# Two cross-attention layers: a copy of layer 0's G moved from ScalarE to VectorE for three batches, two fill products, and two reordered VectorE steps

## The chip, the cores and the metric

The kernel runs on one core of one Trainium2 chip. The metric is the device time of one execution in microseconds (us). Before the change the median of three runs is 77.65 us (77.62 to 78.21).

The core has five engines that run side by side, each with an instruction queue of its own that is worked off in order: PE (TensorE, matrix products; its weight loads are listed as PEld), VectorE (DVE in the rows), ScalarE (ACT), GpSimd (POOL) and SyncE (SP, which here only starts DMAs). An engine waits on semaphores that other engines or DMAs raise.

## The reference, cut to what matters

Two attention layers run over eight batches. The output of the first, normalized, is the query of the second; both take their keys and values from the same context.

```python
# layer 0: x (8, 256, 128), ctx (8, 512, 64); softmax over the 256 queries (axis 1)
q = x @ Wq + bq;  k = ctx @ Wk + bk;  v = ctx @ Wv + bv
w = softmax((q @ k.T) / sqrt(128), axis=1)
h = w @ v + x
x = (h - mean(h)) * rsqrt(var(h) + 1e-6) * gamma + beta
# layer 1: softmax over the 512 keys
Q = x @ Wq1 + bq1;  K = ctx @ Wk1 + bk1;  V = ctx @ Wv1 + bv1
out = x + (softmax(Q @ K.T / sqrt(128)) @ V) @ Wo + bo
```

## The kernel before, in words

Keys are never formed. For each batch the product G = (scale Wk Wq^T) x^T, of 64 rows and two bias rows, is made (`mm_g0`, L382; `mm_g1` in layer 1, L432), and the scores are context times G. To keep float32 accuracy while the scores run on float32r operands, both factors are split in a rounded high part and the rest. For batches 1 to 7 of layer 0:

- ScalarE rounds G into rows 0 to 96 of `g0_hh` (`round_g0`, L611).
- VectorE writes the rest of G to `g0_lq` (`low_g0`, L747).
- ScalarE copies the rounded 64 rows once more, to rows 64 to 127 of `g0_hh` (`repeat_g0`, L663). PE waits for this through the semaphore `g0_ready`.
- PE makes the scores of a batch in two halves of 256 keys each (`mm_s0(b, 0)` and `mm_s0(b, 1)`, L411 and L412).
- VectorE takes the maximum over the queries for a half (`max0(b, h)`, L759), ScalarE the exponentials and their sums (`exp0(b, h)`, L619 and L621), VectorE the reciprocal of the sums (`invert_z0`, L766), GpSimd divides the context by them (`divide_ctx`, L273), and PE multiplies (`mm_rT`, L511; VectorE copies the result out in `copy_rT`, L849) and projects (`mm_y`, L523).

The context gets the same split: VectorE rounds it (`round_cT_h1`, L843, for the batches 0 to 5 only), ScalarE makes a second copy (`round_cT_hl`, L659), and GpSimd computes the rest (`low_cT`, L264), all ahead of the scores of their batch. After `mm_y` VectorE adds x (`add_x`, L786) and takes the statistics (`variance`, L774 and L777), GpSimd derives the inverse deviation (`invert_std`, L283 to L289), VectorE and ScalarE normalize one half each (`norm`, L834 and L654), PE transposes (`mm_ynT`, L425), and layer 1 begins: G of layer 1 is rounded on ScalarE (L631), its rest made on VectorE (`low_g1`, L752), its high rows repeated on VectorE (`repeat_g1`, L853), and the scores, exponentials, transposes (L459) and products (L477, L535) follow.

Nothing is planned by a program: the order on each engine is written out by hand as a loop over i in which a step of batch b stands at i = b plus a fixed offset. So up to six batches are under way at once, in different stages. On VectorE the order within one i, as far as it matters here, is: `variance(i-4)`, `repeat_g1(i-6)`, `copy_rT(i-3)`, `norm(i-5)`, `max0(i-1, 0)`, `invert_z0(i-2, 1)`, `low_g0(i)`, at i = 3 also `scale_weights` (L731, L732), `max0(i-1, 1)`, `add_x(i-3)`, `invert_z0(i-1, 0)`, `low_g1(i-5)`, `round_cT_h1(i+1)`. On ScalarE it is: `round_g0(i+3)`, `exp0(i+2, 0)`, `repeat_g0(i+3)`, `exp0(i+2, 1)`, `round_cT_hl(i+4)`. On GpSimd: `divide_ctx(i, 0)`, `invert_std(i-2)`, `divide_ctx(i, 1)`, `low_cT(i+2)`.

PE starts with products of zeros that nobody reads (`keep_busy`, L347): WARM[0] = 10 of them at the start, WARM[1] = 1 after the first two weight products, WARM[2] = 1 after G of batch 0. Nearly all input loads are started by SyncE, in the order of the batches, and the change touches none of them.

Of the kernel before, what the change touches and what calls it, by code (L numbers as in the profile page):

```python
# [24 lines left out]
F32 = mybir.dt.float32  # L25
# [7 lines left out]
M, L = 512, 64  # L33
# [19 lines left out]
B_WO1 = B_BV1 + L  # L53
B_GAMMA, B_BETA = B_WO1 + E, B_WO1 + E + 1
B_COLS = B_BETA + 1
WARM = (10, 1, 1)
EARLY = 6
FP = 1

# [3 lines left out]
def build(nc, xT, xr, ctxT, ctx, packA, packB, wv0, residual, out):  # L63
    es = ExitStack()
    with es:
        def sb(name, shape, dt=F32):
            return es.enter_context(nc.sbuf_tensor(name, shape, dt))
# [4 lines left out]
        def sem(name):  # L72
            return es.enter_context(nc.semaphore(name))
# [29 lines left out]
        g0_hh = sb("g0_hh", [2 * L, 2, T], F32R)  # L103
# [80 lines left out]
        def two(name):  # L184
            return [sem(f"{name}_{h}") for h in range(2)]
# [3 lines left out]
        cT_ready = sem("cT_ready")  # L189

        g0_f_ready = sem("g0_f_ready")
        g0_mm, g0_h, g0_l, g0_ready = sem("g0_mm"), sem("g0_h"), sem("g0_l"), sem("g0_ready")
        s0_mm, nmax0_ready, w0_ready = two("s0_mm"), two("nmax0_ready"), two("w0_ready")
        rz0_ready, ctxz_ready = two("rz0_ready"), two("ctxz_ready")
# [14 lines left out]
        def load_of(b):  # L209
            return next(n for n, (lo, hi) in enumerate(LOADS) if lo <= b < hi)  # L210
# [130 lines left out]
        def _(pe):  # L341
            t = nc.tensor

            def keep_busy(products, place):

                for _ in range(products):
                    t.matmul(place, warm[:, 0:P], warm[:, :], start=True, stop=True)  # L347

            pe.wait_ge(warm_ready, 1)
            keep_busy(WARM[0], pwarm)  # L350

# [3 lines left out]
            t.matmul(pbg0, pa[:, A_WKT0:A_WKT0 + R], pa[:, A_BQ0:A_BQ0 + 1], start=True, stop=True).then_inc(prep_mm, 1)  # L355
            keep_busy(WARM[1], pwarm)

# [15 lines left out]
            def mm_g0(b):  # L373
# [9 lines left out]
                if b == 0:  # L383
                    keep_busy(WARM[2], pwarm)

            def mm_s0(b, h):
                if b >= 1:
                    pe.wait_ge(w0_ready[h], b)
                if b < FP:
                    pe.wait_ge(g0_f_ready, b + 1)  # L390
                    pe.wait_ge(cT_in[load_of(b)], 16)
                    if b == 0:
                        pe.wait_ge(bias_rows, 1)
                    for c in range(2 * h, 2 * h + 2):
                        last = t.matmul(S0[:, c], ctxT_sb[:, b * M + c * P:b * M + (c + 1) * P], g0_f[:, :], start=True, stop=True)
                    last.then_inc(s0_mm[h], 1)
                    return
                pe.wait_ge(g0_ready, b + 1 - FP)
                if b == 1:
                    pe.wait_ge(bias_rows, 2)  # L400
                if b == 3:
                    pe.wait_ge(bias_rows_late, 2)
                pe.wait_ge(cT_ready, b + 1)
                if b < EARLY:
                    pe.wait_ge(cT_ra, b)
                    pe.wait_ge(cT_r1, b + 1)
                else:
                    pe.wait_ge(cT_hl_cast[load_of(b)], 16)
                    pe.wait_ge(cT_h1_cast[load_of(b)], 16)
                for c in range(2 * h, 2 * h + 2):  # L410
                    t.matmul(S0[:, c], cT_hl[:, b, c * P:(c + 1) * P], g0_hh[:, b % 2], start=True, stop=False)  # L411
                    last = t.matmul(S0[:, c], cT_h1[:, b, c * P:(c + 1) * P], g0_lq[:, b % 2], start=False, stop=True)  # L412
                last.then_inc(s0_mm[h], 1)
# [173 lines left out]
        def _(act):  # L587
# [7 lines left out]
            def copy_weights():  # L595
                act.wait_ge(prep_mm, 4)
                a.activation(Wvo[0:L], pWvo, ACT.Copy).then_inc(prep_act, 1)
                a.activation(Wvo[L:2 * L], pWvo, ACT.Copy).then_inc(prep_act, 1)
# [58 lines left out]
            def round_cT_hl(b):  # L657
                act.wait_ge(cT_in[load_of(b)], 16)
                a.activation(cT_hl[L:2 * L, b], ctxT_sb[0:L, b * M:(b + 1) * M], ACT.Copy).then_inc(cT_ra, 1)  # L659

            def repeat_g0(b):
                act.wait_ge(g0_l, b + 1 - FP)
                a.activation(g0_hh[L:2 * L, b % 2], g0_hh[0:L, b % 2].bitcast(F32), ACT.Copy).then_inc(g0_ready, 1)  # L663
# [19 lines left out]
            def if_batch(step, b, *half):  # L683
                if 0 <= b < B:
                    step(b, *half)

            for i in range(-3, B + 4):
                if_batch(norm, i - 2, 1)
                if i == 2:
                    copy_weights()  # L690
                if_batch(round_g0, i + 3)
                if i == -2:
                    round_cT_hl(1)
                    repeat_g0(1)
                if_batch(copy_r1T, i - 5)
                if_batch(copy_w1T, i - 4)
                if_batch(copy_ynT, i - 2)
                if_batch(exp0, i + 2, 0)
                if_batch(exp1, i - 3, 1)
                if_batch(round_g1, i - 2)  # L700
                if_batch(exp1, i - 3, 0)
                if i + 3 > 1:
                    if_batch(repeat_g0, i + 3)
                if_batch(exp0, i + 2, 1)
                if 2 <= i + 4 < EARLY:
                    round_cT_hl(i + 4)
# [6 lines left out]
        def _(dve):  # L713
            v = nc.vector
# [14 lines left out]
            def scale_weights():  # L729
                dve.wait_ge(prep_mm, 3)  # L730
                v.tensor_tensor(bq1b[:, :], pbq1, pb[:, B_BQ1:B_BQ1 + 1], ALU.add).then_inc(prep_dve, 1)  # L731
                v.tensor_scalar(W1[:, :], pW1, pb[:, B_GAMMA:B_GAMMA + 1], SCALE, ALU.mult, ALU.mult).then_inc(prep_dve, 1)  # L732

            def scale_bias():
                dve.wait_ge(prep_mm, 5)
                v.tensor_scalar(bg[:, 1:2], pbg1, SCALE, None, ALU.mult).then_inc(prep_dve, 1)
                v.tensor_scalar(bg_high[:, 1:2], pbg1, high_g[:, :], SCALE, ALU.mult, ALU.mult).then_inc(prep_dve, 1)

            def add_bias_rows():
                dve.wait_ge(shift_bc_ready, 1)  # L740
                v.tensor_tensor(bias_bc[0:L], pbias, shift_bc[0:L], ALU.add).then_inc(prep_dve, 1)
                v.tensor_tensor(bias_bc[L:2 * L], pbias, shift_bc[L:2 * L], ALU.add).then_inc(prep_dve, 1)
# [94 lines left out]
            def round_cT_hl(b):  # L837
                dve.wait_ge(cT_in[load_of(b)], 16)
                v.tensor_copy(cT_hl[L:2 * L, b], ctxT_sb[0:L, b * M:(b + 1) * M]).then_inc(cT_r, 1)

            def round_cT_h1(b):
                dve.wait_ge(cT_in[load_of(b)], 16)
                v.tensor_copy(cT_h1[0:L, b], ctxT_sb[0:L, b * M:(b + 1) * M]).then_inc(cT_r1, 1)  # L843

            def copy_rT(b):
                dve.wait_ge(rT_mm[1], b + 1)
                if b >= 2:
                    dve.wait_ge(y_mm, b - 1)
                v.tensor_copy(rT[:, b % 2], RT).then_inc(rT_ready, 1)  # L849
# [5 lines left out]
            def if_early(step, b):  # L855

                if 0 <= b < EARLY:
                    step(b)

            def if_batch(step, b, *half):  # L860
                if 0 <= b < B:
                    step(b, *half)

            for i in range(-1, B + 6):
                if_batch(variance, i - 4)
                if_batch(repeat_g1, i - 6)
                if i == 5:
                    scale_bias()
                if_batch(copy_rT, i - 3)
                if_batch(norm, i - 5, 0)  # L870
                if_batch(invert_z1, i - 7)
                if_batch(max0, i - 1, 0)
                if_batch(copy_w1T, i - 7)
                if_batch(invert_z0, i - 2, 1)
                if_batch(max1, i - 6, 1)
                if i < B + 5:
                    if_batch(write_out, i - 8)
                if i > 1:
                    if_batch(low_g0, i)
                if i == 3:  # L880
                    scale_weights()
                if_batch(max1, i - 6, 0)
                if i == B + 5:
                    write_out(5)
                if_batch(max0, i - 1, 1)
                if i == -1:
                    round_cT_hl(0)
                if_batch(add_x, i - 3)
                if_batch(invert_z0, i - 1, 0)
                if_batch(low_g1, i - 5)  # L890
                if i == 5:
                    add_bias_rows()
                if_early(round_cT_h1, i + 1)
                if i == 0:
                    low_g0(1)
            copy_w1T(7)
# [51 lines left out]
```

## Time and profile before

| | before |
|---|---|
| median of 3 runs | 77.65 us (77.62 to 78.21) |
| profiled execution, its own time | 77.79 us |
| its span, first to last instruction | 76.0 us |
| PE busy | 70.2 us (92%) |
| VectorE busy | 60.1 us (79%) |
| ScalarE busy | 55.8 us (73%) |
| GpSimd busy | 44.1 us (58%) |

The profile is one execution, and its times are counted from the start of the span. What lies around the span is 77.79 - 76.0 = 1.79 us. A busy PE is not PE at its peak: ends of matrix products are modelled. An instruction's row shows its start, its length, engine, line, what it writes and reads, and in brackets, where the engine stood idle before it, for how long and what released it. An instruction may begin a little before the row of the one ahead of it ends. The chain of waits is followed back from the last instruction; its rows are in order of time.

### The profile page before, as it was taken

What the parts mean: (1) busy time and instruction counts of PE and PEld (TensorE: products, weight loads), DVE (VectorE), ACT (ScalarE), POOL (GpSimd) and SP (SyncE); (2) the same over time, 40 slices, a digit from 0 to 9 for tenths busy, and PEclk for the clock granted to TensorE, in tenths of its full rate; (3) what the DMA queues carried; (4) which work ended last, traced back from release to release, by engine and by line L of the source; (5) the groups of instructions that cost most, each with busy time, mean ns of one, the idle gap of its engine ahead of it and who ended that gap; (6) DMA issues with size and microseconds to landing.
All of it is one profiled execution on the core that took longest, in us unless ns stands there. A gap on an engine that the chain in (4) does not pass through costs nothing.

```text
span 76.0 us, 1717 instructions
## 1 busy us (share of the span) xinstructions
PE 70.2 (92%) x432; PEld 51.6 (68%) x432; DVE 60.1 (79%) x180; ACT 55.8 (73%) x161; POOL 44.1 (58%) x84
## 2 busy tenths in 40 slices
PE   4999699999979989999999999999997999999970
PEld 3858465969648749698479857956964859486940
DVE  4458759499998999999959995975979878797640
ACT  3326999999999958999995985673376595939420
POOL 5948358477989868986981827536533770510200
DMA  0988899999632050000000020020020020100222
GB/s 11 239 236 255 211 263 330 226 270 292 230 73 82 6 132 4 0 0 0 9 0 0 0 69 0 0 73 1 9 63 6 0 73 0 47 22 0 69 76 70
DMA packets 5943, 6.55 MB, mean 86 GB/s; under 512 B 621, under 2 KB 4526, under 8 KB 5934
## 3 DMA queue, kind: packets, MB, share of 16 engines
q1 hardware_dynamic: 5550, 5.72, 27.2%
q0 software_dynamic: 160, 0.52, 2.8%
q10 hardware_dynamic: 224, 0.20, 1.0%
q8 instruction: 4, 0.07, 0.3%
q14 instruction: 5, 0.04, 0.2%
HBM read 5.39 MB, written 1.05 MB: 85 GB/s over the span
## 4 chain that ended last, share of the span: by engine, by line
PE 71%; DVE 9%; ACT 7%; issue 4%; DMA 4%; SPq 1%; DVEq 0%
PE WT L511 12%; PE WT L459 9%; PE bank L477 7%; PE S L445 6%; PE S L446 5%; PE WT L523 5%; PE bank L382 4%; PE bank L432 4%; DMA xT_sb<-in_xT 4%; PE bank L535 4%; PE S L411 3%; PE S L412 3%; PE bank L425 3%; ACT w L619 2%; DVE stats L774 2%
## 5 line engine op out<-in xcount | busy, mean ns | idle before, releaser
L511 PE MATMUL WT<-w,ctxz 128*65 128x256 f32 x64 | 15.3, 381 | 0.0
L759 DVE TENSOR_REDUCE nmax<-S 128x2 f32<-128x512 f32 x16 | 10.9, 684 | 1.4 <-PE S L412 1.2
L511 PEld LDWEIGHTS WT<-w,ctxz 128*65 128x65 f32 x64 | 8.5, 137 | 5.2 <-issue 1.2
L273 POOL TENSOR_TENSOR ctxz<-ctx_sb,rz 128x130 f32<-128x130 f32 x16 | 6.8, 423 | 8.3 <-DVE rz L766 8.1
L646 ACT ACTIVATE w1T<-WT 128x512 f32<-128x512 f32 x8 | 4.8, 596 | 8.6 <-PE WT L459 8.6
L792 DVE TENSOR_REDUCE nmax<-S 128x1 f32<-128x512 f32 x16 | 10.8, 677 | 0.2 <-PE S L446 0.2
L639 ACT ACTIVATE w<-S,nmax 128x512 f32<-128x512 f32 x16 | 11.0, 687 | 0.0
L264 POOL TENSOR_TENSOR cT_hl<-ctxT_sb,cT_h 64x512 fp32r<-64x512 f32 x8 | 10.1, 1267 | 1.5 <-DVE cT_h L843 1.5
L302 POOL TENSOR_TENSOR x1b<-x1g,bias_bc 128x256 f32<-128x256 f32 x8 | 5.8, 728 | 8.8 <-DVE o_sb L815 8.5
L459 PE MATMUL WT<-ident,w 128*128 128x128 f32 x64 | 9.7, 276 | 0.0
L459 PEld LDWEIGHTS WT<-ident,w 128*128 128x128 f32 x64 | 7.6, 140 | 3.0 <-issue 1.5
L411 PE MATMUL S<-g_hh,cT_hl 128*128 128x256 f32 x28 | 8.7, 333 | 0.9 <-ACT w L621 0.7
L445 PE MATMUL S<-cT_hl,g_hh 128*128 128x512 f32 x16 | 7.8, 486 | 0.7 <-DVE g_hh L853 0.7
L619 ACT ACTIVATE w<-S,nmax 128x256 f32<-128x256 f32 x16 | 7.5, 472 | 0.4 <-DVE nmax L759 0.2
L621 ACT ACTIVATE w<-S,nmax 128x256 f32<-128x256 f32 x16 | 7.5, 471 | 0.0
L412 PE MATMUL S<-g_lq,cT_h 97*128 97x256 f32 x28 | 7.4, 283 | 0.0
L411 PEld LDWEIGHTS S<-g_hh,cT_hl 128*128 128x128 f32 x28 | 5.3, 190 | 2.2 <-ACT w L621 2.0
L477 PE MATMUL bank<-w1T,ctx_sb 128*64 128x256 f32 x48 | 6.5, 391 | 0.0
L446 PE MATMUL S<-cT_h,g_lq 97*128 97x512 f32 x16 | 6.4, 398 | 0.0
L805 DVE COPY w1T<-WT 128x512 f32<-128x512 f32 x8 | 5.4, 676 | 0.8 <-PE WT L459 0.8
L298 POOL TENSOR_TENSOR x1g<-yn,res_sb 128x256 f32<-128x256 f32 x8 | 5.9, 738 | 0.0
L286 POOL TENSOR_TENSOR rstd<-var_eps,halves 128x2 f32<-128x2 f32 x8 | 5.9, 736 | 0.0
(99 smaller groups left out, 160.1 us busy)
## 6 DMA issues: line engine op xcount, KB each, us to landing
out<-o_sb SPq DMA_DIRECT2D x7, 128.0 KB, 1.8
ctx_sb<-in_ctx SPq DMA_DIRECT2D x4, 130.0 KB, 3.8
ctx_sb<-in_ctx SPq DMA_DIRECT2D x2, 260.0 KB, 6.9
xT_sb<-in_xT SPq DMA_DIRECT2D x4, 128.0 KB, 3.4
x_sb<-in_xr SPq DMA_DIRECT2D x4, 128.0 KB, 3.7
xT_sb<-in_xT SPq DMA_DIRECT2D x2, 256.0 KB, 5.9
ctxT_sb<-in_ctxT SPq DMA_DIRECT2D x2, 256.0 KB, 6.2
x_sb<-in_xr SPq DMA_DIRECT2D x2, 256.0 KB, 7.0
```

Of the source, the lines that this page charges most:

```text
L264: pool.tensor_tensor(cT_hl[0:L, b], ctxT_sb[0:L, b * M:(b + 1) * M], cT_h1[0:L, b].bitcast(F32), ALU.subtract).then_inc(cT_ready, 1)
L411: t.matmul(S0[:, c], cT_hl[:, b, c * P:(c + 1) * P], g0_hh[:, b % 2], start=True, stop=False)
L412: last = t.matmul(S0[:, c], cT_h1[:, b, c * P:(c + 1) * P], g0_lq[:, b % 2], start=False, stop=True)
L445: t.matmul(S1[:, n], g1_hh[:, b % 2, n * P:(n + 1) * P], cT_hl[:, b], start=True, stop=False)
L446: t.matmul(S1[:, n], g1_lq[:, b % 2, n * P:(n + 1) * P], cT_h1[:, b], start=False, stop=True).then_inc(s1_mm[n], 1)
L459: last = t.transpose(WT[:, n, c], w1[:, b % 2, n, c * P:(c + 1) * P], ident[:, :])
L477: last = t.matmul((R1T_5 if b == 5 else R1T)[half], ctx_sb[:, b, c, 0:L], w1T[:, b % 2, c], start=(c < 2), stop=(c >= 2))
L511: last = t.matmul(RT, ctxz[:, b % 2, c], w0[:, b % 2, c], start=(c == 0), stop=(c == NM - 1))
L619: a.activation(w0[:, b % 2, 2 * h], S0[:, 2 * h], ACT.Exp, bias=nmax0[:, b % 2, 2 * h:2 * h + 1], accum_out=z0[:, b % 2, 2 * h:2 * h + 1])
L639: a.activation(w1[:, b % 2, n], S1[:, n], ACT.Exp, bias=nmax1[:, b % 2, n:n + 1], accum_out=z1[:, b % 2, n:n + 1]).then_inc(w1_ready[n], 1)
L759: v.tensor_reduce(nmax0[:, b % 2, 2 * h:2 * h + 2], S0[:, 2 * h:2 * h + 2], AX.X, ALU.max, negate=True).then_inc(nmax0_ready[h], 1)
L792: v.tensor_reduce(nmax1[:, b % 2, n:n + 1], S1[:, n], AX.X, ALU.max, negate=True).then_inc(nmax1_ready[n], 1)
```

## The change

- **Copy moved.** For batches 2, 3 and 4 of layer 0 the repeat of G's rounded rows leaves ScalarE's queue and stands on VectorE's right behind `low_g0` of the same batch, ahead of `max0(b-1, 1)`. It raises a new semaphore `g0_early`, and PE's `mm_s0` waits on that for these batches. Batch 1 and batches 5 to 7 stay on ScalarE.
- **Fill products.** WARM[1] goes from 1 to 3.
- **Statistics.** `repeat_g1(i-6)` stands ahead of `variance(i-4)` instead of behind it, in every i.
- **One cast.** `round_cT_h1(5)` stands at i = 4 right behind the new copy instead of at the end of that i.

```diff
-WARM = (10, 1, 1)
+WARM = (10, 3, 1)
...
+        g0_early = sem("g0_early")
...
-                pe.wait_ge(g0_ready, b + 1 - FP)
+                if 2 <= b < 5:
+                    pe.wait_ge(g0_early, b - 1)
+                else:
+                    pe.wait_ge(g0_ready, 1 if b == 1 else b - 3)
...
-                if i + 3 > 1:
+                if i + 3 >= 5:
                     if_batch(repeat_g0, i + 3)
...
+            def repeat_g0(b):
+                dve.wait_ge(g0_l, b + 1 - FP)
+                v.tensor_copy(g0_hh[L:2 * L, b % 2], g0_hh[0:L, b % 2].bitcast(F32)).then_inc(g0_early, 1)
...
             for i in range(-1, B + 6):
+                if_batch(repeat_g1, i - 6)
                 if_batch(variance, i - 4)
-                if_batch(repeat_g1, i - 6)
...
                 if i > 1:
                     if_batch(low_g0, i)
+                if 2 <= i < 5:
+                    repeat_g0(i)
+                if i == 4:
+                    round_cT_h1(5)
...
-                if_early(round_cT_h1, i + 1)
+                if i < 4:
+                    if_early(round_cT_h1, i + 1)
```

## Rows read from the trace of the kernel before

**Rows 1.** Stretches: bounds and length, each engine's busy us (instructions), granted clock, DMA.
```profile
10.00:20.00 10.00, 9.67 (x60) 7.63 (x60) 8.15 (x26) 9.66 (x31) 6.63 (x13) 1.00 1.03 287
20.10:25.30 5.20, 4.61 (x29) 3.46 (x28) 4.71 (x18) 4.98 (x17) 4.86 (x10) 1.00 0.26 67
28.30:55.90 27.60, 27.60 (x179) 21.11 (x180) 24.17 (x75) 21.50 (x65) 17.87 (x37) 1.00 0.04 11
```

**Rows 2.** Chain of waits: start us, length us, engine, tile, line.
```profile
28.28 0.40 PE bank L425 x2
...
57.42 0.47 DVE stats L774 x2
...
58.14 0.30 DVE g_hh L853
```

**Rows 3.** Timeline, four engines, around batch 2's copy: start, length, instruction.
```profile
11.24 1.27 POOL L264 TENSOR_TENSOR cT_hl<-ctxT_sb,cT_h 64x512 fp32r<-64x512 f32 x1
11.40 0.49 DVE L747 SCALAR_TENSOR_TENSOR g_lq<-bank,bg,g_hh 97x256 fp32r<-97x256 f32 x1 [0.59 <-ACT g_hh L611]
11.80 0.68 DVE L759 TENSOR_REDUCE nmax<-S 128x2 f32<-128x512 f32 x1
...
12.30 0.41 ACT L663 ACTIVATE g_hh<-g_hh 64x256 fp32r<-64x256 f32 x1
...
12.74 0.47 ACT L619 ACTIVATE w<-S,nmax 128x256 f32<-128x256 f32 x1
...
12.81 0.36 PE L411 MATMUL S<-g_hh,cT_hl 128*128 128x256 f32 x1 [0.16 <-ACT g_hh L663]
```

**Rows 4.** Lines L853 and L843: lengths in ns min/median/max, first and last start; then timeline.
```profile
L853 DVE CAST g_hh<-g_hh x8: 286/288/290, 27.2 to 66.8; 64x256 fp32r<-64x256 f32 x8
...
L843 DVE CAST cT_h<-ctxT_sb x6: 398/409/1059, 4.8 to 20.3; 64x512 fp32r<-64x512 f32 x6
...
19.63 1.27 POOL L264 TENSOR_TENSOR cT_hl<-ctxT_sb,cT_h 64x512 fp32r<-64x512 f32 x1
...
20.34 0.85 DVE L843 CAST cT_h<-ctxT_sb 64x512 fp32r<-64x512 f32 x1
```

**Rows 5.** Timeline, VectorE, GpSimd and ScalarE, around batch 3's copy.
```profile
13.57 0.69 DVE L759 TENSOR_REDUCE nmax<-S 128x2 f32<-128x512 f32 x1 [0.37 <-PE S L412]
...
14.78 1.27 POOL L264 TENSOR_TENSOR cT_hl<-ctxT_sb,cT_h 64x512 fp32r<-64x512 f32 x1
...
15.04 0.48 DVE L747 SCALAR_TENSOR_TENSOR g_lq<-bank,bg,g_hh 97x256 fp32r<-97x256 f32 x1 [0.70 <-ACT g_hh L611]
15.44 0.15 DVE L731 TENSOR_TENSOR bq1b<-S,pb 128x1 f32<-128x1 f32 x1
...
15.73 0.68 DVE L759 TENSOR_REDUCE nmax<-S 128x2 f32<-128x512 f32 x1
...
16.45 0.47 ACT L619 ACTIVATE w<-S,nmax 128x256 f32<-128x256 f32 x1
```

**Rows 6.** Timeline, VectorE, GpSimd and ScalarE, around batch 4's copy.
```profile
18.75 0.48 DVE L747 SCALAR_TENSOR_TENSOR g_lq<-bank,bg,g_hh 97x256 fp32r<-97x256 f32 x1
19.11 0.20 POOL L289 TENSOR_TENSOR shift<-nmean,rstd 128x2 f32<-128x2 f32 x1
19.27 0.40 POOL L273 TENSOR_TENSOR ctxz<-ctx_sb,rz 128x130 f32<-128x130 f32 x1
19.33 0.69 DVE L759 TENSOR_REDUCE nmax<-S 128x2 f32<-128x512 f32 x1
...
20.16 0.47 ACT L619 ACTIVATE w<-S,nmax 128x256 f32<-128x256 f32 x1
```

**Rows 7.** Timeline: first normalization of batch 1; PE behind layer 1's copy of batch 5.
```profile
27.85 0.33 DVE L834 TENSOR_SCALAR yn<-y,mv,rstd 128x128 f32<-128x128 f32 x1
...
58.48 0.50 PE L445 MATMUL S<-cT_hl,g_hh 128*128 128x512 f32 x1 [0.50 <-DVE g_hh L853]
```

**Rows 8.** Timeline, PE, the start.
```profile
1.05 2.31 PE L347 MATMUL S<-warm 128*128 128x256 bf16 x10 [1.05 <-DVE warm L717]
...
4.20 1.17 PE L382 MATMUL bank<-xT_sb,W 128*97 128x256 f32 x2
...
8.08 0.60 PE L382 MATMUL bank<-xT_sb,W 128*97 128x256 f32 x2
```

## The prediction

> **What bounds the kernel now.** I read the busy time by stretches first, then the chain of waits in order of time, then each engine's timeline where the chain leaves PE. From 28.3 to 55.9 us PE is busy for all of 27.60 us, while VectorE has 24.17 and ScalarE 21.50 [rows 1]. What reaches PE later at 28 us is therefore later at the end, and nothing in between gives it back. Before that stretch ScalarE is the fullest, 9.66 of 10 us from 10 to 20 and 4.98 of 5.20 from 20.1 to 25.3; VectorE and GpSimd are not far behind [rows 1]. There the two depend on each other in turn: ScalarE rounds G, VectorE makes the rest of G and then the maximum of the other half, and ScalarE's next exponentials wait for that maximum. The chain enters the full stretch of PE at 28.28 with the transposes of batch 1 [rows 2], which wait for VectorE's normalization, over at 27.85 + 0.33 = 28.18 [rows 7]. Behind the stretch, the chain leaves PE once more: statistics at 57.42, repeat of layer 1's G at 58.14 [rows 2], and PE stands idle for 0.50 us until 58.48 for it [rows 7].
>
> **The copy.** ScalarE loses three copies of 0.41 us [rows 3], VectorE gains three of 0.288 us, the length of the same copy in layer 1 [rows 4]. What counts is what stands behind them. On VectorE that is the maximum that the next exponentials wait for.
>
> A row speaks against the short length. The cast of the context takes about 0.41 us in most of its six cases and up to 1.059 in two [rows 4]. In the one at 20.34 GpSimd's subtraction had begun at 19.63 and ended at 20.90; the cast ended at 20.34 + 0.85 = 21.19, that is 0.29 behind it [rows 4]. So VectorE's cast stands still while GpSimd works, and needs 0.29 from then on, 0.11 less than undisturbed. The Trainium skill, "SBUF — State Buffer", section "Who interferes with whom", names the mechanism: a copy or cast of VectorE in a mode with two ports and a GpSimd instruction exclude each other for a whole instruction, and whichever comes first keeps the other out. By that rule the case without blocking, below, has no chance; the rows give it a small one, since the new copy is half as wide as the cast.
>
> Batch 2: the rest of G is ready at 11.40 + 0.49 = 11.89, in the middle of GpSimd's subtraction, which lasts to 11.24 + 1.27 = 12.51 [rows 3]. The copy then ends at 12.51 + (0.29 - 0.11) = 12.69. ScalarE's ended at 12.30 + 0.41 = 12.71, and PE began at 12.81 [rows 3]: nothing gained there. The maximum moves from 11.80 to 12.69 and ends 0.68 later, at 13.37; with the 0.04 us between a maximum's end (15.73 + 0.68 = 16.41) and its exponentials at 16.45 [rows 5], these start at 13.41 instead of 12.74 [rows 3], 0.67 late. The place freed on ScalarE is spent waiting.
>
> Batch 3: the rest of G follows ScalarE [rows 5], so it ends at 15.04 + 0.48 + 0.67 = 16.19. GpSimd's subtraction is later too, but by less: VectorE's 0.89 is reduced by the 0.37 that it waited for PE at 13.57 [rows 5], leaving 0.52, so it runs from 15.30 to 16.57. The copy ends at 16.57 + 0.18 = 16.75. Two small steps take 15.73 - 15.44 = 0.29 [rows 5]; the maximum starts at 17.04 less an overlap of some 0.04, say 17.0, instead of 15.73, and the exponentials come 1.27 late.
>
> Batch 4: both engines are now about 1.27 late, so I count in the old times. The rest of G ends at 19.23, while GpSimd's last small step runs to 19.31, its division from 19.27 [rows 6] and its subtraction from 19.63 to 20.90 [rows 4]. If the two take turns, the copy ends at about 19.52, the division at 19.9, the cast of batch 5 at 20.2. The maximum starts there instead of at 19.33, ends 0.68 later at 20.88, and the exponentials start at 20.92 instead of 20.16 [rows 6], another 0.76. Sum 1.27 + 0.76 = 2.03 us. Bounds: unblocked at batch 4, 19.52 + 0.33 for the cast, which gives 1.68; with GpSimd keeping its turn through the subtraction, 20.90 + 0.18 + 0.33 = 21.4, end 22.1, which gives 1.27 + 1.96 = 3.23. I take 2.0, turns, as the row that is nearest (the cast at 20.34 ran as soon as GpSimd's instruction was over).
>
> From 20.1 ScalarE is nearly without a pause (4.98 of 5.20), so these 2.0 us pass through the rounding of layer 1's first G to VectorE's `low_g1(0)` and on to the normalization of batch 1, and PE's 28.28 becomes about 30.3. PE's scores, which could start as soon as the copies are there, don't set this. The moved cast shortens the end of i = 4, where it was blocked for 0.85, but `max0(3, 1)` now stands behind it; that is in the sum. GpSimd's `low_cT(5)`, its reader, is queued later, behind batch 3's divisions; no DMA is moved.
>
> **Repeat ahead of statistics.** The copy at 58.14 starts at 57.42 instead, 0.72 earlier. PE waited 0.50 for it, and that is what can go; PE is free from 58.48 - 0.50 = 57.98, just behind the earlier copy's end, so I take 0.45. Between 28 and 56 us it is hidden by PE. At batch 0 it helps the first scores, but the transposes behind them wait for the normalization, which comes after both steps in either order. The price, statistics 0.29 later, falls on GpSimd's standard deviation, which VectorE reads one round later; without that cover it costs up to 0.29 for a batch. Bounds: 0 and 0.50.
>
> **Fill products.** Two more. The first ten take 2.31 us, at most 0.23 each [rows 8]. PE now waits until 4.20 for the load of x; the third fill ends about 0.2 behind that. The first G of batch 0 takes 1.17 us for its pair, that of batch 2 0.60 [rows 8]: PE runs at the lower of its two levels (1.2 against 2.4 GHz) when it starts and at the higher by 8 us, where the granted clock stays at 1.00 in the later stretches [rows 1]. If the fills bring the higher level forward to here, two such pairs save at most 2 x 0.57 = 1.14, net 0.7. No row shows that they do; I take +0.15, bounds +0.2 and -0.7. The Trainium skill, "TensorE: Matmul & The Clock Gate", "Part 1: The HAM clock gate", says that the moment of the rise differs from run to run and that fitting a count of cold products is not worth while; by that the term would be +0.2 at worst and the sum the same.
>
> **Sum** on the profiled execution: 77.79 + 2.03 - 0.45 + 0.15 = 79.5 us. That execution lies 0.14 above the median of 77.65; against the median the forecast is 79.35 us.
>
> **Rivals.**
> (a) Faster: ScalarE is the bound of 10 to 25 us, its 9.66 of 10 speak for that, and VectorE has 1.85 us idle there [rows 1] in which the copies fit. Then three copies leave the path, 3 x 0.41 = 1.23: 77.65 - 1.23 - 0.45 + 0.15 = 76.1. It decides at the exponentials of batch 1's second half: they must start ahead of 12.74. Against it: their maximum was over only at 11.80 + 0.68 = 12.48, so even a copy of no length saves 0.22 of the 0.41. Chance 0.16.
> (b) No blocking: each copy costs its length. Exponentials start 0.08, 0.38 and, with the cast, 0.8 late; 77.65 + 0.8 - 0.45 + 0.15 = 78.15. For it: the copy is short. Against: the row at 20.34. Chance 0.15.
> (c) GpSimd keeps the port at batch 4: 3.23 in place of 2.03, 80.55. For it: GpSimd's division and subtraction follow each other without a gap [rows 4, 6]. Chance 0.14.
> (d) Forecast, but the fills bring the higher clock forward: 79.35 - 0.85 = 78.5. Chance 0.11.
> The forecast keeps 0.44. That the change does not do what it says can hardly be: the copies stand in one queue or the other.
>
> **Numbers.** About 1% of 77.65 is what can be told from no change, so the borders are 76.87 and 78.43. Slower: the forecast, (c) and half of (d), which lies at the border, 0.63. Within: (b) and the other half of (d), 0.21. Faster: (a), 0.16. The range from 77.6 to 80.6 leaves out (a) alone and takes in (b) with the statistics' whole gain or the clock's part, and (c). The slower cases' own range is 78.4 to 80.6.
>
> **What would show it.** The copy of batch 2 on VectorE lasting 0.8 us with its end right behind GpSimd's subtraction; the first exponentials of batch 1's second half at about 13.4; PE's transposes of batch 1 at about 30; no idle PE ahead of the scores of batch 5 in layer 1. The forecast is wrong if the copies take 0.29, if ScalarE has no pause ahead of the second halves of batches 1 to 3, or if the pair of the first G takes 0.6 us.

## The result and the profile after

The changed kernel takes 79.25 us (median of 6 runs) against 77.65 us. The ratio is 1.0172, with a 95% interval from 1.0139 to 1.0204: slower, as forecast. Between the medians lie 1.60 us, by the ratio 0.0172 x 77.65 = 1.34; the forecast had 1.70. Some executions of every kernel here come out a few per cent slower than the rest; the ratios leave them out, so ratios are what the comparisons below rest on. The profiled execution took 79.34 us with a span of 77.5, against 77.79 and 76.0.

The timeline of VectorE, GpSimd, ScalarE and PE around batch 2's copy, in the form of [rows 3] (start, length, instruction, idle time and releaser):

```profile
11.27 1.26 POOL L265 TENSOR_TENSOR cT_hl<-ctxT_sb,cT_h 64x512 fp32r<-64x512 f32 x1
11.43 0.48 DVE L751 SCALAR_TENSOR_TENSOR g_lq<-bank,bg,g_hh 97x256 fp32r<-97x256 f32 x1 [0.60 <-ACT g_hh L615]
11.95 0.74 DVE L851 CAST g_hh<-g_hh 64x256 fp32r<-64x256 f32 x1
12.72 0.69 DVE L763 TENSOR_REDUCE nmax<-S 128x2 f32<-128x512 f32 x1
...
12.79 0.36 PE L415 MATMUL S<-g_hh,cT_hl 128*128 128x256 f32 x1
...
13.45 0.47 ACT L623 ACTIVATE w<-S,nmax 128x256 f32<-128x256 f32 x1 [1.14 <-DVE nmax L763]
```

The copy on VectorE begins at 11.95 and ends at 12.69, just behind GpSimd's subtraction (11.27 + 1.26 = 12.53). PE's scores begin at 12.79, where they began at 12.81 [rows 3]; the maximum begins at 12.72 instead of 11.80, and ScalarE, free since about 12.3, stands idle for 1.14 us. That is the whole change in small: a copy that nobody needed earlier was put in front of a maximum that ScalarE did need. Batch 3 and batch 4, to be held against [rows 5, 6]:

```profile
15.24 1.27 POOL L265 TENSOR_TENSOR cT_hl<-ctxT_sb,cT_h 64x512 fp32r<-64x512 f32 x1
16.26 0.40 DVE L851 CAST g_hh<-g_hh 64x256 fp32r<-64x256 f32 x1
16.99 0.68 DVE L763 TENSOR_REDUCE nmax<-S 128x2 f32<-128x512 f32 x1
17.71 0.47 ACT L623 ACTIVATE w<-S,nmax 128x256 f32<-128x256 f32 x1 [1.09 <-DVE nmax L763]
...
20.37 0.20 POOL L290 TENSOR_TENSOR shift<-nmean,rstd 128x2 f32<-128x2 f32 x1
20.52 0.29 DVE L851 CAST g_hh<-g_hh 64x256 fp32r<-64x256 f32 x1
20.53 0.54 POOL L274 TENSOR_TENSOR ctxz<-ctx_sb,rz 128x130 f32<-128x130 f32 x1
20.84 0.51 DVE L847 CAST cT_h<-ctxT_sb 64x512 fp32r<-64x512 f32 x1
21.03 1.44 POOL L265 TENSOR_TENSOR cT_hl<-ctxT_sb,cT_h 64x512 fp32r<-64x512 f32 x1
21.28 0.67 DVE L763 TENSOR_REDUCE nmax<-S 128x2 f32<-128x512 f32 x1
21.98 0.47 ACT L623 ACTIVATE w<-S,nmax 128x256 f32<-128x256 f32 x1 [1.02 <-DVE nmax L763]
```

At batch 3 ScalarE is 17.71 - 16.45 = 1.26 us late, at batch 4 21.98 - 20.16 = 1.82, with an idle wait for the maximum each time. At batch 4 VectorE and GpSimd take turns: VectorE's copy (0.29) comes first, GpSimd's division takes 0.54 instead of 0.40, VectorE's cast 0.51, GpSimd's subtraction 1.44 instead of 1.27. Of these 1.82 us, 1.79 are still there where ScalarE copies batch 0's transposed rows (L669, then L673), but 1.48 where PE makes layer 1's first G from them (L432, then L436). Before and after:

```profile
23.33 0.38 ACT L669 ACTIVATE ynT<-bank 128x256 f32<-128x256 f32 x1
24.06 0.60 PE L432 MATMUL bank<-ynT,W 128*97 128x256 f32 x2
```

```profile
25.12 0.37 ACT L673 ACTIVATE ynT<-bank 128x256 f32<-128x256 f32 x1
25.54 0.67 PE L436 MATMUL bank<-ynT,W 128*97 128x256 f32 x2
```

In the kernel before, the copy was over at 23.71, and PE, still at scores of layer 0, took it up only at 24.06; in the changed kernel it is over at 25.49 and taken up at 25.54. The normalization of batch 1 and the transposes that wait for it then come 1.60 us late: 29.45 against 27.85 [rows 7], and 29.84 against 28.24 in the timeline ([rows 2] has 28.28, as the chain starts a step where the one before it ends). Of the next two fences the second is from the chain of waits:

```profile
29.45 0.33 DVE L838 TENSOR_SCALAR yn<-y,mv,rstd 128x128 f32<-128x128 f32 x1
```

```profile
29.84 0.44 PE bank L429 x2
...
62.39 0.28 issue
62.67 1.08 PE bank L481 x8
...
74.15 0.88 PE bank L505 x4
```

From there PE is without a pause to 62.39, where before it was so to 57.98; the row of the stretch from 30 to 57 us says so (columns as in [rows 1]), with 27.00 us busy of 27.00:

```profile
30.00:57.00 27.00, 27.00 (x174) 20.38 (x174) 24.03 (x73) 20.95 (x64) 17.43 (x36) 1.00 0.04 11
```

What entered that stretch 1.60 us late left it 1.69 us late, as the transposes at its end show, the first row from before, the second from after:

```profile
57.33 0.66 PE L459 MATMUL WT<-ident,w 128*128 128x128 f32 x4
...
59.02 0.66 PE L463 MATMUL WT<-ident,w 128*128 128x128 f32 x4
```

Behind it the reordered repeat of layer 1's G shows:

```profile
59.23 0.29 DVE L861 CAST g_hh<-g_hh 64x256 fp32r<-64x256 f32 x1
59.57 0.51 PE L449 MATMUL S<-cT_hl,g_hh 128*128 128x512 f32 x1
...
61.70 0.60 DVE L819 SCALAR_TENSOR_TENSOR o_sb<-bank,rz,x1b 128x128 f32<-128x128 f32 x2
62.67 1.08 PE L481 MATMUL bank<-w1T,ctx_sb 128*64 128x256 f32 x8 [0.28 <-issue]
63.30 0.74 POOL L299 TENSOR_TENSOR x1g<-yn,res_sb 128x256 f32<-128x256 f32 x1
63.61 0.57 DVE L861 CAST g_hh<-g_hh 64x256 fp32r<-64x256 f32 x1
```

PE's idle 0.50 us ahead of batch 5's scores [rows 7] is gone: they begin 59.57 - 58.48 = 1.09 late where the transposes just ahead of them were 1.69 late, a gain of 0.60 (the idle time, and some 0.1 by which the row now begins ahead of the end of the one before it). But 3 us on, PE waits 0.28 us in front of L481. In the program these products wait for VectorE's output of batch 3, which ends at 61.70 + 0.60 = 62.30. The profile calls the time "issue" and does not show the 0.37 us from that end to the products, so that this is the cause is read from the program. VectorE could not bring the output forward with PE: it is at work for 3.52 of the 3.59 us from 58.71 to 62.30, and its maximum ahead of the output is as late as the stretch was, 1.70 us, before and after:

```profile
59.41 0.67 DVE L792 TENSOR_REDUCE nmax<-S 128x1 f32<-128x512 f32 x1
...
61.11 0.69 DVE L796 TENSOR_REDUCE nmax<-S 128x1 f32<-128x512 f32 x1
```

And the next repeat, at 63.61, takes 0.57 us: GpSimd has started an instruction of 0.74 at 63.30. At the end 1.45 us are left (74.15 against 72.70 for the same products), so the repeat's net gain is 1.69 - 1.45 = 0.24 in these two executions.

### The profile page after: what moved, and what is told of

It reads as the page before. It is cut to its first block, busy times and chain, and to the rows that moved or that the text cites. A ratio compares the mean times of both kernels' runs of the same rounds, so it can differ in the third digit from the quotient of the medians.

```text
span 77.5 us, 1721 instructions
## 1 busy us (share of the span) xinstructions
PE 70.4 (91%) x434; PEld 51.7 (67%) x434; DVE 62.0 (80%) x183; ACT 54.4 (70%) x158; POOL 43.7 (56%) x84
## 4 chain that ended last, share of the span: by engine, by line
PE 65%; DVE 14%; ACT 12%; issue 5%; DVEq 0%
PE WT L463 10%; PE WT L515 9%; PE bank L481 8%; PE S L449 5%; PE S L450 5%; DVE nmax L763 4%; PE S L348 4%; PE bank L436 4%; PE bank L539 3%; PE WT L527 3%; PE bank L383 3%; ACT w L623 3%; DVE g_lq L751 3%; ACT w L625 2%; ACT cT_hl L663 2%
## 5 line engine op out<-in xcount | busy, mean ns | idle before, releaser
L481 PE MATMUL bank<-w1T,ctx_sb 128*64 128x256 f32 x48 | 6.5, 391 | 0.3 <-issue 0.3
L284 POOL TENSOR_SCALAR var_eps<-mv 128x2 f32<-128x2 f32 x8 | 1.6, 197 | 8.3 <-DVE mv L781 8.2
L527 PE MATMUL WT<-wv_sb,rT 65*128 65x128 f32 x32 | 5.1, 280 | 1.1 <-DVE rT L857 1.1
```

The costliest lines, as they stand in the source:

```text
L481: last = t.matmul((R1T_5 if b == 5 else R1T)[half], ctx_sb[:, b, c, 0:L], w1T[:, b % 2, c], start=(c < 2), stop=(c >= 2))
```

## The experiments

Theory A: a copy or cast within VectorE's SBUF stands still while GpSimd works, the maximum queued behind it makes ScalarE wait, and as both engines are full up to 28 us nothing makes up for it. Against it stood: the order on VectorE alone (B), the other edits (C), VectorE's total of work wherever the copy stands (D).

**The copy alone**

```diff
-WARM = (10, 3, 1)
+WARM = (10, 1, 1)
...
+                if_batch(variance, i - 4)
                 if_batch(repeat_g1, i - 6)
-                if_batch(variance, i - 4)
...
-                if i == 4:
-                    round_cT_h1(5)
...
-                if i < 4:
-                    if_early(round_cT_h1, i + 1)
+                if_early(round_cT_h1, i + 1)
```
(against the changed kernel)

> The copy for batches 2 to 4 moved to VectorE, nothing else of the change. Theory A (the copy stands still behind GpSimd's subtraction, and the maximum queued behind it makes ScalarE wait): the whole price is here, 78.9 to 79.4 us; batch 2's copy lasts about 0.74 us and the first exponentials of batch 1's second half start at 13.4. Rival B (order on VectorE alone, each copy costs 0.29): about 78.3 us. Rival C (the price is that of the other three edits): 77.65 us, as before.

Measured: ratio to the kernel before 1.0189 (1.0165 to 1.0214), 79.0 us. The copies last 0.76, 0.40 and 0.55 us, and ScalarE's idle waits are 1.16, 1.09 and 0.87:

```profile
11.66 0.76 DVE L851 CAST g_hh<-g_hh 64x256 fp32r<-64x256 f32 x1
...
13.17 0.47 ACT L623 ACTIVATE w<-S,nmax 128x256 f32<-128x256 f32 x1 [1.16 <-DVE nmax L763]
...
17.43 0.47 ACT L623 ACTIVATE w<-S,nmax 128x256 f32<-128x256 f32 x1 [1.09 <-DVE nmax L763]
...
21.55 0.47 ACT L623 ACTIVATE w<-S,nmax 128x256 f32<-128x256 f32 x1 [0.87 <-DVE nmax L763]
```

The whole price is the copy's, within the intervals; B's 78.3 and C's 77.65 fall. The start at 13.17 instead of 13.4 belongs to this execution: all of it runs 0.29 us earlier from the first products of G on (the rest of batch 2's G begins at 11.14, not 11.43).

**The rest without the copy.** The changed kernel with PE's wait, ScalarE's condition and VectorE's copy put back as before.

```diff
-                if 2 <= b < 5:
-                    pe.wait_ge(g0_early, b - 1)
-                else:
-                    pe.wait_ge(g0_ready, 1 if b == 1 else b - 3)
+                pe.wait_ge(g0_ready, b + 1 - FP)
...
-                if i + 3 >= 5:
+                if i + 3 > 1:
...
-                if 2 <= i < 5:
-                    repeat_g0(i)
```

> The fills, the repeat of layer 1's G ahead of the statistics and the moved cast; the copy for batches 2 to 4 stays on ScalarE. Theory A: near the kernel before, 77.4 to 77.9 us (fills +0.05, the swap -0.1 to -0.45, the cast 0 to +0.3). Rival C: about 79.2 us, as the changed kernel.

Measured: 1.002 (0.9978 to 1.0062), no difference that can be told. C falls from the other side too.

**The copy made from PSUM.** It writes the same rounded rows, but reads G in PSUM, so that it has no tensor to read from SBUF.

```diff
-                v.tensor_copy(g0_hh[L:2 * L, b % 2], g0_hh[0:L, b % 2].bitcast(F32)).then_inc(g0_early, 1)
+                v.tensor_scalar(g0_hh[L:2 * L, b % 2], G0[0:L], bg[0:L, 0:1], None, ALU.add).then_inc(g0_early, 1)
```

> The changed kernel, but VectorE's copy makes the rounded rows again from G in PSUM (bias added) instead of copying them within SBUF; place, waits and count stay. Theory A: the copies no longer stand still, batch 2's lasts about 0.4 us instead of 0.74, the exponentials of batch 1's second half start at about 13.1 instead of 13.45, and the time lies between, 78.3 to 78.9 us. If the copy's length is not due to GpSimd: 79.2 us, and 0.7 us for the copy at batch 2 again.

Measured: 1.0404 (1.0355 to 1.0453), 80.6 us, far above what either expected. The timeline shows why, and it is the theory's own mechanism in another place:

```profile
11.67 1.26 POOL L265 TENSOR_TENSOR cT_hl<-ctxT_sb,cT_h 64x512 fp32r<-64x512 f32 x1
12.35 0.48 DVE L851 TENSOR_SCALAR g_hh<-bank,bg 64x256 fp32r<-64x256 f32 x1
...
21.10 1.26 POOL L265 TENSOR_TENSOR cT_hl<-ctxT_sb,cT_h 64x512 fp32r<-64x512 f32 x1
21.25 1.40 DVE L847 CAST cT_h<-ctxT_sb 64x512 fp32r<-64x512 f32 x1
22.57 0.67 DVE L763 TENSOR_REDUCE nmax<-S 128x2 f32<-128x512 f32 x1
...
23.28 0.47 ACT L623 ACTIVATE w<-S,nmax 128x256 f32<-128x256 f32 x1 [2.10 <-DVE nmax L763]
```

Batch 2's copy now takes 0.48 us in the middle of GpSimd's subtraction (11.67 to 12.93) and does not wait for it. This is another instruction, so its length is not that of the copy within SBUF; that one's own length is the 0.29 of [rows 4], and not the 0.74 of the changed kernel. But at batch 4 the longer copy brings the cast of batch 5 to 21.25, 0.15 behind the start of GpSimd's next subtraction; the cast lasts 1.40 us, until 0.29 behind that instruction's end at 22.36, and ScalarE stands idle for 2.10. The Trainium skill, "SBUF — State Buffer", section "Who interferes with whom", says that, between a VectorE instruction in a mode with two ports, which a cast can enter, and GpSimd, the one that starts first keeps the other out for its whole instruction; this pair of rows agrees (0.15 us decided over 1.0). It also says that a VectorE instruction with at most one input in SBUF, outside the modes with two ports, does not contend; the 0.48 us of the copy from PSUM agree.

**The same with the cast back in its old place**

```diff
-                if i == 4:
-                    round_cT_h1(5)
...
-                if i < 4:
-                    if_early(round_cT_h1, i + 1)
+                if_early(round_cT_h1, i + 1)
```
(against the run before)

> The run with the copy made from PSUM, and the cast of batch 5 back at the end of its i. Theory A (in that run the cast met GpSimd's subtraction, stood still 1.0 us and held up the maximum of batch 3's second half): the maximum starts about 1.3 us earlier against the run before, and the time falls from 80.6 to 79.2 to 79.7 us. Rival: PSUM reads of the copy hold PE or ScalarE up; then the time stays at about 80.5 us.

Measured: 1.0125 (1.0091 to 1.0159). The maximum begins at 21.26 instead of 22.57, the 1.3 us forecast, and the cast lasts 0.40:

```profile
21.26 0.69 DVE L763 TENSOR_REDUCE nmax<-S 128x2 f32<-128x512 f32 x1
...
22.27 0.40 DVE L847 CAST cT_h<-ctxT_sb 64x512 fp32r<-64x512 f32 x1
```

The two profiled executions stand 1.3 us apart in span (78.8 and 77.5), which agrees. The median, 78.65 us, fell by 1.97, more than forecast; the profiled execution, at 79.36 us, was the slowest of its five. Where the others gained the further 0.7 no trace shows; in the profiled one the first products of G begin at 5.49, after 0.92 us of waiting for the load of x, where the changed kernel's begin at 4.36. Against the copy alone (1.0189), with the copies in the same places, the copies that do not stand still cost 1.0125, though each takes 0.48 instead of an undisturbed 0.29. So standing still makes about a third of the price of 1.89%, and the rest comes with the work ahead of the maximum. What three undisturbed copies of 0.29 us would cost was not run.

**The copy behind the maximum**

```diff
-                if 2 <= i < 5:
-                    repeat_g0(i)
...
                 if_batch(max0, i - 1, 1)
+                if 2 <= i < 5:
+                    repeat_g0(i)
```
(against the changed kernel)

> The changed kernel with VectorE's copy behind the maximum of batch b-1's second half instead of ahead of it. Theory A (what counts is what is queued behind the copy): ScalarE no longer waits there, the exponentials of batch 1's second half start at about 12.5, PE's scores of batch 2 at about 12.8 as before, and the time falls to 77.6 to 78.3 us, batch 4's copy still standing still behind GpSimd. Rival D (VectorE's total of added work sets the time, wherever the copy stands): 79 us or more.

Measured: 1.0087 (1.0049 to 1.0124), 78.2 us: half of the price is gone by the order alone, so D falls as the main cause. ScalarE's wait at batch 2 shrinks from 1.14 to 0.24, and batch 2's copy, placed where GpSimd's subtraction is just over, takes 0.29. Batch 4's does not:

```profile
12.26 0.29 DVE L851 CAST g_hh<-g_hh 64x256 fp32r<-64x256 f32 x1
...
12.26 0.47 ACT L623 ACTIVATE w<-S,nmax 128x256 f32<-128x256 f32 x1 [0.24 <-DVE nmax L763]
...
19.95 1.26 POOL L265 TENSOR_TENSOR cT_hl<-ctxT_sb,cT_h 64x512 fp32r<-64x512 f32 x1
20.20 1.16 DVE L851 CAST g_hh<-g_hh 64x256 fp32r<-64x256 f32 x1
```

It stands still behind a subtraction begun at 19.95, until 0.15 us behind its end at 21.21.

**Batch 2's copy alone; batches 2 and 3 behind the maximum.** The first is the copy alone with its three ranges cut to batch 2; the second has them cut to 2 and 3 and the copy behind `max0(i - 1, 1)`. The count of `g0_ready` that PE waits for in the later batches is fitted to this (b - 1 and b - 2 in place of b - 3).

```diff
-                if 2 <= b < 5:
+                if 2 <= b < 3:
...
-                if i + 3 >= 5:
+                if i + 3 >= 3:
...
-                if 2 <= i < 5:
+                if 2 <= i < 3:
```

> Only batch 2's copy on VectorE, ahead of the maximum, nothing else changed. Theory A (batch 2's block makes ScalarE 0.67 us late, and ScalarE has no slack behind it): 78.1 to 78.4 us, +0.5 to +0.7. Rival: the block is absorbed and the price comes at batches 3 and 4: below 77.9 us.

> Batches 2 and 3 only, the copy behind the maximum, nothing else changed. Theory A: ScalarE gains about 0.2 us at batch 2 and as much at batch 3, VectorE pays 0.3 us each for what stands behind, batch 4 is as before: 77.2 to 77.8 us. If VectorE's total of work sets the time: 78.2 us.

Measured: 1.0056 (1.0024 to 1.0088), that is 0.56% of 77.65 or 0.43 us for batch 2's block alone, a little under what was expected; and 1.0024 (0.9993 to 1.0056), no difference, for the two copies behind the maximum. The second shows that taking these copies off ScalarE gains nothing even where they stand behind the maximum: its saved 0.41 us for each turn into waits for the maximum, 0.24 us at batch 2 and 0.53 at batch 3.

```profile
12.59 0.47 ACT L623 ACTIVATE w<-S,nmax 128x256 f32<-128x256 f32 x1 [0.24 <-DVE nmax L763]
...
16.30 0.47 ACT L623 ACTIVATE w<-S,nmax 128x256 f32<-128x256 f32 x1 [0.53 <-DVE nmax L763]
```

**The reordered repeat alone; the fills alone.** The kernel before with the two lines of `repeat_g1` and `variance` swapped, and the kernel before with WARM = (10, 3, 1).

```diff
+                if_batch(repeat_g1, i - 6)
                 if_batch(variance, i - 4)
-                if_batch(repeat_g1, i - 6)
```

```diff
-WARM = (10, 1, 1)
+WARM = (10, 3, 1)
```

> Only the repeat of layer 1's G ahead of the statistics. By the prediction's term: -0.45 us, 77.2 us. By the changed kernel's trace, where a wait of 0.28 us stands in front of the products of batch 4 in layer 1 instead: -0.1 to -0.25 us, 77.4 to 77.55 us.

> Only the two further fill products. By the prediction's term and its bounds: +0.15 us, from -0.7 to +0.2. By the traces so far, where the first pair of G takes 0.75 to 1.17 us with and without the fills: no change that can be told, 77.5 to 77.8 us.

Measured for the repeat: 0.9988 (0.9965 to 1.0011), no difference that can be told (0.1 us by the ratio), with the same new wait of 0.28 us and the same blocked repeat (0.57) as in the changed kernel:

```profile
60.80 1.08 PE L478 MATMUL bank<-w1T,ctx_sb 128*64 128x256 f32 x8 [0.28 <-issue]
...
61.74 0.57 DVE L858 CAST g_hh<-g_hh 64x256 fp32r<-64x256 f32 x1
```

And 1.0002 (0.9970 to 1.0034) for the fills: nothing.

**Relief in both engines.** The trace from 20 to 25 us suggested a version of its own: take the blocked cast of batch 5 out of VectorE's chain (to behind `low_g0(5)`), then also ScalarE's copies of the folded weights out of the same stretch, then the reordered repeat as well.

```diff
                 if i > 1:
                     if_batch(low_g0, i)
+                if i == 5:
+                    round_cT_h1(5)
...
-                if_early(round_cT_h1, i + 1)
+                if i != 4:
+                    if_early(round_cT_h1, i + 1)
...
-                if i == 2:
-                    copy_weights()
...
                 if 2 <= i + 4 < EARLY:
                     round_cT_hl(i + 4)
+                if i == 2:
+                    copy_weights()
```

> The kernel before, with the cast of batch 5 behind the rest of batch 5's G instead of at the end of the i before; nothing else changed. Theory A (from 20 to 25 us ScalarE is as full as VectorE, so freeing VectorE of a blocked cast alone gives nothing): 77.5 to 77.7 us. Rival: VectorE alone sets the time there, then the 0.76 us of the chain come back in part, 77.1 us or less.

> As the run with the cast later, and ScalarE's two copies of the folded weights (0.53 us) stand behind the exponentials of batch 4 instead of ahead of the rounding of batch 5. Theory A: both engines are relieved in the same stretch, layer 1 starts 0.3 to 0.5 us earlier, 77.2 to 77.4 us. Rival: 77.65 us, if PE sets the time there already.

> As the run before it in this call, and the repeat of layer 1's G ahead of the statistics. Theory A: the gains add up, 77.0 to 77.3 us, faster than the kernel before. Rival: 77.6 us or more.

Measured: 0.9968 (0.9921 to 1.0015), 0.9955 (0.9908 to 1.0001) and 0.9968 (0.9920 to 1.0016). All three lean to faster by 0.3 to 0.5%, but the interval of each takes in no change, so whether one of them beats the kernel before stays open. By the ratios they are at 77.4, 77.3 and 77.4 us: the first lies between what its two theories gave, the second in the range expected, and the third misses its 77.0 to 77.3. The gains of the last two edits do not add up in a way that could be told.

## Why the prediction was right, and where it was off

- **Batch 2** came as worked out: the copy's end forecast for 12.69 was at 12.69, the exponentials forecast for 13.41 began at 13.45, PE's scores gained nothing. That the copy stands still because of GpSimd is shown by the ends: in ten of the traces there are 32 copies of 64x256 within SBUF that took more than 0.30 us, in layer 0 and 1, and each of them ended 0.15 to 0.16 us behind the end of a GpSimd instruction, whether that was one of 0.40 or of 1.27 us. The copy behind the maximum shows why it costs (the order). No run moved GpSimd's subtraction itself.
- **Batch 3** too: maximum 17.0 forecast, 16.99 measured; exponentials 1.27 late forecast, 1.26 measured.
- **Batch 4** was sized 0.2 us too high. The two took turns, and the copy ended where it was put (19.52 + 1.27 = 20.79 forecast, 20.81 measured). But behind it GpSimd's division needed only 0.26 us more instead of some 0.4 (it ended at 21.07), and the maximum began 0.07 ahead of the end of the cast's row, at 21.28 instead of 20.2 + 1.27 = 21.47. The exponentials were 1.82 us late, not 2.03. What rival (c) feared, GpSimd keeping its turn, happened to the cast in the run with the copy from PSUM, at 80.6 us; that (c) had 80.55 is chance, as it was worked out for another order.
- **From there to PE** the step "pass through" failed in part. Of 1.82 us on ScalarE 1.60 arrived at the normalization of batch 1 and at PE's transposes, which came at 29.84 and not at 30.3. The slack was not in ScalarE, whose 4.98 of 5.20 [rows 1] the prediction had looked at, but between ScalarE and PE: ScalarE's copy of the transposed batch 0 had lain ready for 0.35 us in the kernel before, and 0.05 were left of it. The term of the sum was 2.03; by the trace it was 1.56 at the transposes and 1.65 at the end of PE's full stretch, after 0.04 that the changed kernel's execution was late from the start.
- **The repeat ahead of the statistics** was the term that missed most for its size: 0.45 forecast, 0.24 in the changed kernel's trace and some 0.1 alone, where the interval takes in no change. The wait that it removed was really gone; what I did not look for is what is late next. PE now reached the products of batch 4 too early for VectorE's output of batch 3 (as read from the program), as the swap gave VectorE no time, only another order. And the next repeat came to stand beside a GpSimd instruction: GpSimd's steps for a batch wait for its statistics, which now came later, so that GpSimd was 63.30 - 61.79 = 1.51 us late there and VectorE only 63.09 - 61.93 = 1.16. The prediction asked who reads the statistics, and not for PE's next waits.
- **The fills**: +0.15 forecast, 0.04 in the trace (ScalarE's rounding of batch 1's G begins at 6.51 instead of 6.47), nothing in the timing of the fills alone. Rival (d) did not happen. That PE starts at the lower of its levels was read from lengths alone (1.17 us against 0.60): the granted clock reads 1.00 from 0 to 3, 3 to 5 and 5 to 8 us in the kernel before as well.
- The errors have opposite signs: 0.4 us too much for the copy and 0.1 for the fills, 0.2 too much gain for the repeat. That 79.35 came so near to 79.25 is in part luck.
- Rival (a) had the right premise, a full ScalarE, and the wrong conclusion. The runs with the copy behind the maximum show that ScalarE stays full only as long as VectorE's maxima come in time.

## What to carry to other kernels

Before work is moved from a full engine to one with room, look at what stands behind the new place in that engine's queue, and who waits for it: here three copies of 0.3 us in front of maxima cost 1.5 us, and two behind them, for batches 2 and 3, nothing that could be told. For a VectorE copy or cast within SBUF, lay GpSimd's instructions beside the place where it will run; in these runs one that was held up by a GpSimd instruction ended, but for one cast, 0.15 us (the copy) or 0.28 to 0.30 us (the cast) behind it. When a wait of a full engine is removed, walk on along that engine to its next waits before booking the gain, and look whether the engine that it will wait for has room.

## What the runs showed of the hardware that was not expected

A copy that is pending on VectorE can get in between two GpSimd instructions that would otherwise follow each other at once (20.52, with GpSimd's division taking 0.54 instead of 0.40). In the run of the copy alone it was the other way about: copy and division both begin at 20.24, the division takes its 0.40, the copy 0.55 and ends 0.15 us behind it, and the subtraction, begun at 20.60, takes 1.31 instead of 1.27. A cast that came 0.15 us behind the start of a subtraction took 1.40 us in the run with the copy from PSUM, and the copy from PSUM itself ran undisturbed beside GpSimd.

The length of the first two pairs of G's products changes from execution to execution, with and without the fills: 1.17 and 1.06 us in the kernel before, 1.06 and 1.04 in the changed one, but 0.75 and 0.67 in the run of the copy alone, which has no further fills. The first row is the changed kernel's, the second that run's:

```profile
4.36 1.06 PE L383 MATMUL bank<-xT_sb,W 128*97 128x256 f32 x2
...
4.23 0.75 PE L383 MATMUL bank<-xT_sb,W 128*97 128x256 f32 x2
```

The granted clock reads 1.00 for both, the higher of PE's two levels (2.4 against 1.2 GHz), in every stretch from the start on. The lengths suggest that PE came to its full pace earlier in the second, though it had done two fills fewer; what decides that no run shows. In the run of the copy alone batch 2's rest of G came 0.29 us earlier, as much as several of the terms argued about here.
